# Wide attention with half of the output products issued beside the last turning, and three small loads waited for apart from a large one

## The chip, the cores and the metric

The kernel runs on one core of a Trainium2 chip, in one launch. The metric is the device time in microseconds (us) of that launch; lower is better. Engines are named as in the profile: PE (matrix products; PEld its weight loads), DVE, ACT and POOL (elementwise work), SP (which here only issues DMAs). Each engine runs its own instructions in the order in which they were written, and waits for the others by semaphores.

## What is computed

Two transformer layers over x of 16 x 64 tokens with 256 features. Layer 0 is a cross attention, a self attention with relative positions (16 heads of 64), and a quantised feed-forward part. Layer 1 is a cross attention, a self attention that mixes three attentions, and an expert feed-forward part. The change touches the two self attentions. In the reference, cut to what matters:

```python
# layer 0, self attention
q, k, v = jnp.einsum('bsx,xAnh->Abnsh', input, w)
a = jnp.einsum('bnqh,bnkh->bnqk', q + q_bias[:, None, :], k) * h ** (-0.5) + relative_causal(pos_scores)
a = softmax(where(mask, a, NEG_INF));  o = jnp.einsum('bnqk,bnkh->bqnh', a, v).reshape(b, s, n * h)
out = o @ (out_kernel * scale) + out_bias

# layer 1, self attention; _mha is a 4-head attention with its own input and output weights
causal_ctx = _mha(hidden, hidden, ca_Win, ca_bin, ca_Wout, ca_bout, 4)
ctx = ctx * (1.0 - CAUSAL_W) + causal_ctx * CAUSAL_W
meta_ctx = _mha(ctx, ctx, mc_Win, mc_bin, mc_Wout, mc_bout, 4)
ctx = ctx * (1.0 - META_W) + meta_ctx * META_W
return ctx @ Wo + bo
```

## The kernel before

The 1024 tokens are 8 tiles of 128 (TT), the 256 features 2 chunks of 128 (DC), and a PSUM bank holds 512 columns, so that a matrix of 256 features by 1024 tokens is 4 "units" of 128x512 (2 chunks by NH = 2 halves of the tokens). All is float32, and a product shows as two matmul records in the profile. The order on each engine is written by hand: a list of stages, each with a function for each engine, run one after the other. A stage's work starts as soon as its semaphores allow, so stages overlap.

`wide_attention` is used three times, as "a0" (layer 0, 8 groups of two heads, with positions), "ca" and "mc" (layer 1, 2 groups of two heads each, without). For a group g it projects q, k (`project_qk`, 4 units) and v (`project_v`), makes scores, and DVE and ACT turn them into probabilities (`softmax_head`, `exps`, `softmax_tail`). PE turns the probabilities of each of the two heads (`turn`, 4 transposes of 128x128 a head), ACT moves them out of PSUM (`move_turned`), PE multiplies them by v (`values`, 64x64 pieces), and `move_o` writes the result with its bias into the tile `out` (`o_wide` for ca and mc). In the last group nothing is left to project, and PE runs 21 dummy products there (`keep_busy`, line 80, on a tile of ones) between the `values` of group 0 and the last `turn`. In ca and mc both groups' `move_o` are on DVE, at the end.

`feature_projection` follows ca and mc: 7 dummies, a wait for all of o_wide, then for each of the 4 units two products (k = 0 and k = 1, the two groups of o_wide), then 7 dummies. ACT takes each unit out of PSUM (`take`), and DVE mixes it into `mixed` (after ca) or `k_all` (after mc). The units go by feature chunk first: m, n = divmod(u, NH). mc then starts on `mixed`, when all 4 units are done (mixed_done 4); after mc, `out_projection` starts on `k_all`, when all 4 are done (final_done 4), with 8 tiles of 128 tokens, 4 PSUM banks in a ring, and DVE adding each tile to x_tok and following it with the statistics of the next norm.

In `first_self_attention` (a0) the stage `prep` loads five tiles on SP's queue under one semaphore (`weights`): a_query, a_key and a_causal (32 KB each), a_bo (128 KB) and a_wo (the output kernel, 1 MB). POOL waits for all five, then converts a_causal (prepared 1) and goes on with a_xp and the splitting of weights and inputs. PE's unit u = 0 of group 0 waits for the first half of the features alone; from unit u = 1 it waits for `ready`: both halves of the features, prepared 1, and all five loads. The stage `scaling` (POOL) multiplies a_wo by a constant near the end of a0.

## Time and profile before

| | us |
|---|---|
| median of 3 runs | 806.11 |
| lowest, highest | 805.9, 808.93 |
| profiled execution, its own time | 806.44 |
| its span from the first to the last instruction | 804.6 |
| PE busy | 738.0 (92%) |
| DVE, ACT, POOL busy | 534.7, 401.7, 270.7 |
| mean granted TensorE clock | 0.988 |

The span lies inside the profiled execution's own time, 1.8 us shorter. The stages of the change lie, in the profile's time, at 157 to 167 us (the start of a0), 649 to 676 us (the second group of ca and its output), and 693 to 722 us (the same of mc, and the start of the last output projection).

### The profile page before, as it was taken

The numbers are of one execution on the slowest core, as the hardware profiler recorded it, in microseconds if no ns is written. First come the engines' busy times: TensorE is split into PE (matmuls) and PEld (weight loads), VectorE is DVE, ScalarE is ACT, GpSimd is POOL, SyncE is SP. The second block draws the span as 40 slices with busy tenths as digits, with TensorE's granted clock in tenths as the row PEclk, the third lists the DMA queues.
The fourth block names the chain that finished last, engine by engine and source line by source line (L and its number), as shares of the span: only waits on it lengthen the run. The fifth ranks groups of instructions, "written<-read, shape, count | busy, mean of one in ns | idle before, by whom it ended". The sixth has DMA issues, their size and how long they took to land.

```text
span 804.6 us, 19532 instructions
## 1 busy us (share of the span) xinstructions
PE 738.0 (92%) x7720; PEld 540.4 (67%) x7720; DVE 534.7 (66%) x1197; ACT 401.7 (50%) x1026; POOL 270.7 (34%) x333
## 2 busy tenths in 40 slices
PE   8899999889999997999879999999888799998997
PEld 4688888657777876847746776775455464656786
DVE  4588787815655544599856888877579852357676
ACT  3567766433333331075656777764346633334553
POOL 4656786172111600030026566611123203300451
PEclk9999999999999999999999999999989999999999
DMA  5411013020000201012301111600000000000011
GB/s 167 154 33 41 29 49 111 15 74 26 25 25 25 82 8 48 0 40 79 92 13 42 41 41 41 201 33 1 0 1 2 2 2 1 22 1 0 27 33 53
DMA packets 26051, 33.76 MB, mean 42 GB/s; under 512 B 3809, under 2 KB 17265, under 8 KB 25970
## 3 DMA queue, kind: packets, MB, share of 16 engines
q1 hardware_dynamic: 25970, 32.63, 13.1%
q8 instruction: 57, 0.93, 0.5%
q14 instruction: 24, 0.20, 0.1%
HBM read 31.55 MB, written 1.05 MB: 41 GB/s over the span
## 4 chain that ended last, share of the span: by engine, by line
PE 64%; ACT 15%; DVE 13%; issue 4%; DMA 2%; POOL 2%; SPq 0%; DVEq 0%; ACTq 0%; POOLq 0%
ACT L1p L979 7%; PE psum L1341 6%; PE psum L72 5%; PE psum L73 4%; PE psum L74 4%; PE psum L412 3%; PE psum L1312 3%; PE psum L516 3%; PE psum L891 3%; PE psum L80 3%; PE psum L1982 3%; PE psum L881 3%; PE psum L904 2%; PE psum L1326 2%; PE psum L1880 2%
## 5 line engine op out<-in xcount | busy, mean ns | idle before, releaser
L979 ACT ACTIVATE L0p<-psum,L0nm 128x256 f32<-128x256 f32 x128 | 59.0, 473 | 41.3 <-DVE L0nm L1013 41.3
L979 ACT ACTIVATE L1p<-psum,L1nm 128x256 f32<-128x256 f32 x128 | 58.9, 472 | 32.2 <-DVE L1nm L1013 32.2
L1013 DVE TENSOR_REDUCE L1nm<-psum 128x1 f32<-128x256 f32 (+1 forms) x96 | 42.8, 502 | 6.2 <-PE psum L881 6.1
L1509 DVE TENSOR_REDUCE a_nm<-psum 128x8 f32<-128x512 f32 x16 | 11.0, 685 | 53.3 <-PE psum L1375 53.3
L1013 DVE TENSOR_REDUCE L0nm<-psum 128x1 f32<-128x256 f32 (+1 forms) x96 | 42.8, 501 | 1.4 <-PE psum L881 1.4
L80 PE MATMUL psum<-ones_bf 128*128 128x512 bf16 x172 | 40.8, 390 | 1.0 <-POOL ones_bf L164 1.0
L2563 DVE SCALAR_TENSOR_TENSOR x_tok<-psum,m_prob,x_tok 128x256 f32<-128x256 f32 x64 | 26.9, 474 | 13.0 <-PE psum L74 13.0
L1266 POOL TENSOR_TENSOR a_w_high<-ahead_ctx,ones 128x512 fp32r<-128x512 f32 x7 | 9.1, 1296 | 73.8 <-DMA ahead_ctx<-in_L_attn_pos 73.8
L1341 PEld LDWEIGHTS psum<-ahead_ctx,a_xp 128*128 128x128 f32 x256 | 29.2, 192 | 6.3 <-issue 3.2
L891 PE MATMUL psum<-identity,L1p 128*128 128x128 f32 x256 | 33.2, 273 | 0.0
L891 PE MATMUL psum<-identity,L0p 128*128 128x128 f32 x256 | 33.2, 273 | 0.0
L80 PEld LDWEIGHTS psum<-ones_bf 128*128 128x128 bf16 x172 | 16.7, 100 | 21.7 <-issue 3.6
L1341 PE MATMUL psum<-ahead_ctx,a_xp 128*128 128x128 f32 x256 | 30.6, 278 | 0.0
L1462 ACT ACTIVATE a_p<-a_p 128x512 f32<-128x512 f32 x16 | 10.1, 632 | 40.1 <-DVE a_p L1511 40.1
L1500 DVE TENSOR_TENSOR a_r<-psum,a_query 128x512 f32<-128x512 f32 x32 | 19.9, 682 | 14.4 <-PE psum L1326 14.4
L516 PE MATMUL psum<-ahead_ctx,x_wk 128*128 128x256 f32 x128 | 29.3, 381 | 0.0
L891 PEld LDWEIGHTS psum<-identity,L0p 128*128 128x128 f32 x256 | 29.0, 142 | 0.3 <-issue 0.3
L891 PEld LDWEIGHTS psum<-identity,L1p 128*128 128x128 f32 x256 | 29.0, 142 | 0.3 <-issue 0.3
L1028 DVE COPY L1pt<-psum 128x512 f32<-128x512 f32 x32 | 22.1, 691 | 8.7 <-PE psum L891 6.8
L2417 POOL TENSOR_TENSOR m_up_high<-m_up_raw,ones 128x256 fp32r<-128x256 f32 x8 | 5.9, 741 | 64.2 <-PE psum L74 64.2
L1456 ACT ACTIVATE a_v<-psum 128x512 f32<-128x512 f32 x16 | 9.6, 597 | 35.4 <-PE psum L1341 35.4
L1096 POOL TENSOR_TENSOR L1ctx_high<-L1ctx,ones 128x512 fp32r<-128x512 f32 x16 | 20.4, 1275 | 18.3 <-PE psum L74 18.3
(347 smaller groups left out, 2269.2 us busy)
## 6 DMA issues: line engine op xcount, KB each, us to landing
L0ctx<-in_ctx SPq DMA_DIRECT2D x16, 256.0 KB, 2.6
ahead_ctx<-in_ctx SPq DMA_DIRECT2D x16, 256.0 KB, 2.6
L1ctx<-in_ctx SPq DMA_DIRECT2D x16, 256.0 KB, 2.6
ahead_ctx<-in_L_attn_w SPq DMA_DIRECT2D x8, 385.5 KB, 2.8
f_raw<-in_w_t SPq DMA_DIRECT2D x8, 256.0 KB, 3.3
x_tok<-in_x SPq DMA_DIRECT2D x2, 512.0 KB, 4.7
a_wo<-in_L_attn_out_kernel SPq DMA_DIRECT2D x1, 1024.0 KB, 7.1
m_up_raw<-in_L_ffn_W SPq DMA_DIRECT2D x8, 128.0 KB, 2.4
```

The source lines that it names most:

```text
L72: ins = pe.matmul(out, left[0], right[0], start=start, stop=False)
L73: ins = pe.matmul(out, left[0], right[1], start=False, stop=False)
L74: return pe.matmul(out, left[1], right[0], start=False, stop=stop)
L80: pe.matmul(c.psum[:, bank, :].rearrange("p (a n) -> p a n", n=P), c.ones_bf[:], bc(c.ones_bf[:], 1, BANK // P), start=True, stop=True)
L412: ins = pe.matmul(c.psum[:, t % ring, 0:D], feat[:, k, t * P:(t + 1) * P], weight[:, k, :], start=(k == 0), stop=(k == chunks - 1))
L516: ins = pe.matmul(bank[:, m * NKV:(m + 1) * NKV], wk[:, k, m * P:(m + 1) * P], self.ctx_t[b % self.RING][:, k, :], start=(k == 0), stop=(k ...
L881: ins = pe.matmul(c.psum[:, i, 0:NKV], q_diag[b % 2][rows, chunk, :, :].rearrange("p j q -> p (j q)"), k, start=False, stop=True)
L891: ins = pe.transpose(c.psum[:, TURN_BANK + t, i * P:(i + 1) * P], probs[n % 2][:, i, t * P:(t + 1) * P], c.identity[:])
L979: ins = act.activation(probs[slot][:, i, :], c.psum[:, i, 0:NKV], ACT.Exp, bias=neg_max[:, slot, i:i + 1], accum_out=row_sum[:, slot, i:i ...
L1013: dve.tensor_reduce(neg_max[:, n % 2, low:high], c.psum[:, low:high, 0:NKV], AX.X, ALU.max, negate=True).then_inc(max_done, 1)
L1341: ins = pe.matmul(bank[:, t * P:(t + 1) * P], x_paired[:, k, quad, parity, :], w[slot][:, 2, k, :], start=(k == 0), stop=(k == DC - 1))
L2563: ins = dve.scalar_tensor_tensor(c.x_tok[:, t, :], c.psum[:, DOWN_BANK + t % 4, 0:D], weight(t), c.x_tok[:, t, :], ALU.mult, ALU.add)
```

## The change

In a0, SP holds back the loads of a_bo and a_wo until prepared 1. POOL, DVE and PE wait for the three small loads (a count of 48) instead of all five; the stage `scaling` now waits for all.

In ca and mc (a new argument next_weight), the dummies ahead of the last `turn` go from 21 to 14. After the turning of head 0 PE waits for group 0's output and issues the k = 0 products of units 0 and 1 of the output product; after the turning of head 1 those of units 2 and 3. The `move_o` of group 0 goes from DVE to ACT, behind the exponentials of group 1. `feature_projection` keeps only the k = 1 products, one for each unit, and loses both sets of 7 dummies. Its units now go by token half first (n, m = divmod(u, DC)) in the banks 2, 3, 0, 1. mc's unit u = 0 waits for mixed_done 2 and its unit 1 for 4. The last out_projection waits for final_done 2 at tile 0 and for 4 at tile 2, with its ring of banks beginning at bank 2. Every out_projection now has a second wait at tile 2.

```diff
@@ out_projection
-    ring = 4
+    ring, first_bank = 4, 2 if feat_first else 0
...
-        for sem, value in feat_ready:
-            pe.wait_ge(sem, value)
         for t in range(TT):
+            for sem, value in {0: feat_first or feat_ready, 2: feat_ready}.get(t, ()):
+                pe.wait_ge(sem, value)
...
-                ins = pe.matmul(c.psum[:, t % ring, 0:D], feat[:, k, t * P:(t + 1) * P],
+                ins = pe.matmul(c.psum[:, (first_bank + t) % ring, 0:D], feat[:, k, t * P:(t + 1) * P],
@@ wide_attention, tensor
-        def turn(g):
+        def turn(g, beside=None):
...
                 ins.then_inc(turned, 1)
+                if beside:
+                    beside(pe, h)
...
+        def beside_turning(pe, h):
+            if next_weight is None:
+                return
+            if h == 0:
+                pe.wait_ge(o_moved, 2 * (g0 + 1))
+                early_features(c, pe, next_weight, out, (0, 1))
+            else:
+                pe.wait_ge(shifted, heads * (g0 + 2))
+                early_features(c, pe, next_weight, out, (2, 3))
...
-                        keep_busy(c, pe, UNIT_BANK, 21)
-                    turn(g)
+                        keep_busy(c, pe, UNIT_BANK, 14)
+                    turn(g, beside_turning)
@@ wide_attention, scalar
+        def move_o(g, slot):
+            act.wait_ge(v_bias_copied, g0 + g + 1)
+            for e in range(2):
+                act.wait_ge(pv_done, 2 * (g0 + g) + e + 1)
+                dst, src = output(g, e)
+                act.activation(dst, src, ACT.Identity, bias=v_bias[slot][:]).then_inc(o_moved, 1)
...
                 if more:
                     exps(g + 1)
+                if more and next_weight is not None:
+                    move_o(g, slot)
@@ wide_attention, vector
-                if late_output and last:
-                    outputs = [] if slot == 0 else [(g - 1, 0), (g, 1)]
-                else:
-                    outputs = [(g, slot)]
-                for o in outputs:
-                    move_o(*o)
+                if next_weight is None or g:
+                    move_o(g, slot)
@@ first_self_attention
         weights.dma(sp, causal32[:], dram["causal"])
+
+        sp.wait_ge(prepared, 1)
         weights.dma(sp, bo[:], bc(dram["L0_attn_out_bias"], 0, P))
         weights.dma(sp, wo[:], dram["L0_attn_out_kernel"].rearrange("(k p) n -> p k n", p=P))
+    small_loads = (weights.sem, 16 * 3)
...
-        weights.wait(pool)
+        pool.wait_ge(*small_loads)
         pool.tensor_copy(pos.causal[:], causal32[:]).then_inc(prepared, 1)
...
-             (prepared, 1), (weights.sem, weights.total)]
+             (prepared, 1), small_loads]
@@ feature_projection
+def feature_bank(u):
+    return (2, 3, 0, 1)[u]
+def early_features(c, pe, weight, xin, units):
+    for u in units:
+        n, m = divmod(u, DC)
+        pe.matmul(c.psum[:, feature_bank(u), :], weight[:, 0, m * P:(m + 1) * P], xin[:, 0, n * BANK:(n + 1) * BANK],
+                  start=True, stop=False)
...
-        keep_busy(c, pe, 3, 7)
         for sem, value in ready:
             pe.wait_ge(sem, value)
         for u in range(DC * NH):
-            m, n = divmod(u, NH)
-            for k in range(DC):
-                ins = pe.matmul(c.psum[:, u, :], weight[:, k, m * P:(m + 1) * P],
-                                xin[:, k, n * BANK:(n + 1) * BANK], start=(k == 0), stop=(k == DC - 1))
-            ins.then_inc(done, 1)
-        keep_busy(c, pe, 7, 7)
+            n, m = divmod(u, DC)
+            pe.matmul(c.psum[:, feature_bank(u), :], weight[:, 1, m * P:(m + 1) * P], xin[:, 1, n * BANK:(n + 1) * BANK],
+                      start=False, stop=True).then_inc(done, 1)
@@ second_self_attention
-        None, [(mixed_done, 4)], (10, 8), wide_tiles["mc"])
+        None, [(mixed_done, 4)], (10, 8), wide_tiles["mc"], xin_ready_first=[(mixed_done, DC)],
+        next_weight=w["mc_Wout"])
...
-    stages.append(out_projection(c, norm_use, out_use, k_all, DC, w["Wo"], weights, [(final_done, 4)], bo))
+    stages.append(out_projection(c, norm_use, out_use, k_all, DC, w["Wo"], weights, [(final_done, 4)], bo,
+                                 feat_first=[(final_done, DC)]))
```

What this does to the order of an engine is shown at three places. On PE, from ca's last turning to the end of its output product (ca_p are probabilities, ca_pt the turned ones, a_o_wide is o_wide, ones_bf the dummies' tile); before:

```order
L80 MATMUL psum<-ones_bf 128x512 x21
L1386 MATMUL psum<-identity,ca_p 128x128 [waits w_pt_moved0,w_probs_ready]
L1386 MATMUL psum<-identity,ca_p 128x128 x3
L1386 MATMUL psum<-identity,ca_p 128x128 [waits w_pt_moved1,w_probs_ready]
L1386 MATMUL psum<-identity,ca_p 128x128 x3
L1404 MATMUL psum<-ca_pt,ca_v 64x64 [waits w_o_moved,w_pt_moved1,w_pt_moved0]
L1404 MATMUL psum<-ca_pt,ca_v 64x64 x31
L80 MATMUL psum<-ones_bf 128x512 x7
L1880 MATMUL psum<-a_o_wide,a_ca_Wout 128x512 [waits w_o_moved]
L1880 MATMUL psum<-a_o_wide,a_ca_Wout 128x512 x7
L80 MATMUL psum<-ones_bf 128x512 x7
```

and after it, on the same engine and from the same turning:

```order
L1386 MATMUL psum<-identity,ca_p 128x128 [waits w_pt_moved0,w_probs_ready]
L1386 MATMUL psum<-identity,ca_p 128x128 x3
L1902 MATMUL psum<-a_o_wide,a_ca_Wout 128x512 [waits w_o_moved]
L1902 MATMUL psum<-a_o_wide,a_ca_Wout 128x512
L1386 MATMUL psum<-identity,ca_p 128x128 [waits w_pt_moved1,w_probs_ready]
L1386 MATMUL psum<-identity,ca_p 128x128 x3
L1902 MATMUL psum<-a_o_wide,a_ca_Wout 128x512 [waits w_shifted]
L1902 MATMUL psum<-a_o_wide,a_ca_Wout 128x512
L1406 MATMUL psum<-ca_pt,ca_v 64x64 [waits w_o_moved,w_pt_moved1,w_pt_moved0]
L1406 MATMUL psum<-ca_pt,ca_v 64x64 x31
L1916 MATMUL psum<-a_o_wide,a_ca_Wout 128x512 [waits w_o_moved]
L1916 MATMUL psum<-a_o_wide,a_ca_Wout 128x512 x3
```

Four of the eight products have moved ahead of the value products, and both sets of seven dummies are gone.

On ACT at the same place (ca_p the exponentials, a_inner the output product); before:

```order
L1467 ACTIVATE ca_pt<-psum 128x512 [waits w_turned] x2
L1462 ACTIVATE ca_p<-ca_p 128x512 [waits w_shifted] x2
L1467 ACTIVATE ca_pt<-psum 128x512 [waits w_turned] x2
L2034 ACTIVATE a_inner<-psum,a_cols 128x512 [waits ca_out_done] x4
L1453 ACTIVATE mc_q<-psum,mc_w 128x512 [waits w_act_units,mixed_done]
```

and after:

```order
L1479 ACTIVATE ca_p<-ca_p 128x512 [waits w_shifted] x2
L1491 ACTIVATE a_o_wide<-psum,ca_vb 128x4x128 [waits w_pv_done,w_v_bias_copied]
L1491 ACTIVATE a_o_wide<-psum,ca_vb 128x4x128 [waits w_pv_done]
L1484 ACTIVATE ca_pt<-psum 128x512 [waits w_turned] x2
L2068 ACTIVATE a_inner<-psum,a_cols 128x512 [waits ca_out_done] x4
```

Two instructions have come in between the exponentials and the last move of turned probabilities.

On SP, at the five loads of a0; before:

```order
L444 DMA a_query<-in_pos_query 128x64 [waits x_ready]
L444 DMA a_key<-in_pos_key 128x64
L444 DMA a_causal<-in_causal 128x64
L444 DMA a_bo<-in_L_attn_out_bias 128x256
L444 DMA a_wo<-in_L_attn_out_kernel 128x8x256
```

and after:

```order
L445 DMA a_query<-in_pos_query 128x64 [waits x_ready]
L445 DMA a_key<-in_pos_key 128x64
L445 DMA a_causal<-in_causal 128x64
L445 DMA a_bo<-in_L_attn_out_bias 128x256 [waits a0_prepared]
L445 DMA a_wo<-in_L_attn_out_kernel 128x8x256
```

The order is the same, with a wait ahead of the fourth load.

## Rows read from the trace of the kernel before

**Rows 1.** The page's part 4: shares of the chain that ended last.

```profile
PE 64%; ACT 15%; DVE 13%; issue 4%; DMA 2%; POOL 2%; SPq 0%; DVEq 0%; ACTq 0%; POOLq 0%
```

**Rows 2.** Chain in order of time, start of a0: start us, length us, what.

```profile
158.69 7.12 DMA a_wo<-in_L_attn_out_kernel
...
165.86 0.25 POOL a_causal L1622
...
166.36 5.39 PE psum L1312 x12
```

**Rows 3.** Timeline there: start, length, engine, line, operation, [idle before <-releaser].

```profile
157.73 0.44 SPq L444 DMA_DIRECT2D a_causal<-in_causal  x1
...
161.56 1.95 PE L1312 MATMUL psum<-xn_feat,ahead_ctx 128*128 128x512 f32 x4
161.69 0.69 DVE L310 COPY xn_feat<-psum 128x512 f32<-128x512 f32 x1 [0.24 <-PE psum L338]
...
166.33 2.27 POOL L1255 COPY a_xp<-xn_feat 128x512 f32<-128x512 f32 x4 [0.23 <-POOL a_causal L1622]
```

**Rows 4.** DMA issues by line: KB each, median us from issue to landing.

```profile
a_causal<-in_causal SPq DMA_DIRECT2D x1, 32.0 KB, 2.3
```

**Rows 5.** Chain in order of time, end of ca to mc's first product.

```profile
657.76 0.93 PE psum L1404 x64
658.69 4.64 PE psum L80 x21
663.33 0.45 PE psum L1386 x4
...
663.80 1.19 ACT ca_pt L1467 x2
...
665.11 1.20 PE psum L1404 x61
666.31 1.62 PE psum L80 x7
667.92 7.08 PE psum L1880 x16
...
676.51 7.13 PE psum L1312 x16
```

**Rows 6.** Timeline of DVE and ACT over the same stretch.

```profile
660.56 0.63 ACT L1462 ACTIVATE ca_p<-ca_p 128x512 f32<-128x512 f32 x1 [0.69 <-DVE ca_p L1511]
...
661.39 0.69 DVE L1520 TENSOR_TENSOR ca_p<-ca_p,ca_rs 128x512 f32<-128x512 f32 x1
...
662.95 0.69 DVE L1520 TENSOR_TENSOR ca_p<-ca_p,ca_rs 128x512 f32<-128x512 f32 x1
...
666.40 1.41 DVE L1530 TENSOR_SCALAR a_o_wide<-psum,ca_vb 128x512 f32<-128x512 f32 x2 [1.44 <-PE psum L1404]
...
675.04 0.69 ACT L2034 ACTIVATE a_inner<-psum,a_cols 128x512 f32<-128x512 f32 x1 [1.03 <-PE psum L1880]
...
675.76 0.69 DVE L2043 SCALAR_TENSOR_TENSOR a_mixed<-o_feat,a_inner 128x512 f32<-128x512 f32 x1 [1.02 <-ACT a_inner L2034]
```

**Rows 7.** Chain in order of time, mc's output and the last output projection.

```profile
712.49 7.08 PE psum L1880 x16
...
721.16 6.30 PE psum L412 x28
```

**Rows 8.** Timeline of PE at the end of a0.

```profile
320.33 5.85 PE L412 MATMUL psum<-a_wo,a_o 128*128 128x256 f32 x26 [1.61 <-issue]
```

**Rows 9.** Windows: length, busy PE, PEld, DVE, ACT, POOL, granted clock, DMA, GB/s.

```profile
304.40:307.80 3.40, 0.47 (x18) 0.32 (x16) 3.33 (x7) 1.26 (x2) 0.00 (x0) 1.00 0.04 16
307.80:311.20 3.40, 3.17 (x8) 2.55 (x9) 3.06 (x7) 0.00 (x0) 0.00 (x0) 0.51 0.02 5
...
320.30:324.00 3.70, 3.67 (x17) 3.29 (x18) 0.00 (x0) 0.00 (x0) 0.00 (x0) 1.00 0.02 4
...
591.20:598.00 6.80, 6.69 (x66) 3.95 (x66) 4.86 (x10) 3.51 (x9) 1.99 (x4) 0.50 0.01 2
```

More of the change, by code:

```diff
@@ L386, in wait_feat, with out_projection @@
         eng.wait_ge(sem, value)
-def out_projection(c, use, out_use, feat, chunks, weight, weights, feat_ready, bias, early=()):
+def out_projection(c, use, out_use, feat, chunks, weight, weights, feat_ready, bias, early=(), feat_first=None):
     s = Stage()
@@ L419, in vector @@
             dve.wait_ge(out_done, TT * out_use + t + 1)
-            dve.tensor_tensor(c.x_tok[:, t, :], c.psum[:, t % ring, 0:D], c.x_tok[:, t, :],
+            dve.tensor_tensor(c.x_tok[:, t, :], c.psum[:, (first_bank + t) % ring, 0:D], c.x_tok[:, t, :],
                               ALU.add).then_inc(x_ready, 1)
@@ L1170, in wide_attention @@
                    scratch_free, first_units, w_tile=None, xin_ready_first=None, banks_free=(), middle=None,
-                   before_last_turn=None, w_pos=None, split=None):
+                   before_last_turn=None, w_pos=None, split=None, next_weight=None):
     s = Stage()
@@ L1193, in wide_attention @@
     unit_dve = 4 if positions else 0
-    late_output = not positions
     v_bias = [c.sb(f"{name}_vb{i}", [P, 1], F32, scope) for i in range(2)]
@@ L1440, in tensor, with output @@
         body(groups // 2 - 1, last=True)
+    def output(g, e):
+        return (out[:, g, :].rearrange("p (q e n) -> p e q n", e=2, n=P)[:, e],
+                c.psum[:, O_BANK + e, :].rearrange("p (q n) -> p q n", n=P))
     def scalar(act, first):
@@ L1527, in move_o @@
                 dve.wait_ge(pv_done, 2 * (g0 + g) + e + 1)
-                dst = out[:, g, :].rearrange("p (q e n) -> p e q n", e=2, n=P)[:, e]
-                src = c.psum[:, O_BANK + e, :].rearrange("p (q n) -> p q n", n=P)
+                dst, src = output(g, e)
                 dve.tensor_scalar(dst, src, 1.0, v_bias[slot][:], ALU.mult, ALU.add).then_inc(o_moved, 1)
@@ L1616, in sync @@
         weights.dma(sp, causal32[:], dram["causal"])
+        sp.wait_ge(prepared, 1)
         weights.dma(sp, bo[:], bc(dram["L0_attn_out_bias"], 0, P))
         weights.dma(sp, wo[:], dram["L0_attn_out_kernel"].rearrange("(k p) n -> p k n", p=P))
+    small_loads = (weights.sem, 16 * 3)
     def gpsimd(pool):
-        weights.wait(pool)
+        pool.wait_ge(*small_loads)
         pool.tensor_copy(pos.causal[:], causal32[:]).then_inc(prepared, 1)
     def vector(dve):
-        weights.wait(dve)
+        dve.wait_ge(*small_loads)
     prep.sync, prep.gpsimd, prep.vector = sync, gpsimd, vector
     ready = [*feat_ready(c, norm_use),
-             (prepared, 1), (weights.sem, weights.total)]
+             (prepared, 1), small_loads]
     early = (2, 3)
@@ L1644, in gpsimd @@
     def gpsimd(pool):
+        weights.wait(pool)
         pool.tensor_scalar(wo[:], wo[:], out_scale, None, ALU.mult).then_inc(prepared, 1)
@@ L1887, in scalar @@
             act.wait_ge(done, u + 1)
-            move_act(act, u, c.psum[:, u, :])
+            move_act(act, u, c.psum[:, feature_bank(u), :])
     def vector(dve):
@@ L2023, in second_self_attention @@
         None, [(x_ready, TT * norm_use)], (8, 8), wide_tiles["ca"], banks_free=[(p_moved, 3 * units)],
-        middle=core.start)
+        middle=core.start, next_weight=w["ca_Wout"])
     narrow_scope.close()
@@ L2032, in move_act @@
         def move_act(act, u, bank):
-            m, n = divmod(u, NH)
+            n, m = divmod(u, DC)
             act.activation(dst[:, m, n * BANK:(n + 1) * BANK], bank, ACT.Identity, scale=factor,
@@ L2039, in move @@
         def move(dve, u):
-            m, n = divmod(u, NH)
+            n, m = divmod(u, DC)
             at = slice(n * BANK, (n + 1) * BANK)
```

## The prediction, made before the changed kernel ran

> **What bounds the kernel now.** I read the shares of the chain that ended last first. PE holds 64% of it, DMA 2% [rows 1]. So a saving counts where PE's own work gets shorter, or where PE waits. I then read the chain in order of time at the three places that the change touches.
>
> The start of a0: the chain passes through the 1 MB load of a_wo, issued at 158.69 and landed at 165.81; then POOL's conversion of a_causal, and only then PE's next product at 166.36 [rows 2]. The timeline shows what PE could have done. It had issued unit 0 at 161.56 (4 records). A float32 product of 512 columns takes about 0.87 us, as 16 records take 7.08 [rows 5], 8 products, of which some 0.1 is the start. Unit 0 is two products, so PE was free at 161.56 + 1.73 = 163.3. The other half of the features was ready at 161.69 + 0.69 = 162.38 [rows 3]. PE thus stood from 163.3 to 166.36 for data that nothing uses before the end of a0.
>
> The end of ca: the whole chain is on PE and what it waits for. Values of group 0 end at 658.69; 21 dummies run to 663.33; the last turning, ACT's two moves, the values of group 1 to 666.31; DVE's two moves of the output; the output product from 667.92 to 675.00; and mc's first product at 676.51 [rows 5]. The timeline gives the last wait: the fourth unit is taken by ACT at 675.04 (0.69) and mixed by DVE at 675.76 (0.69), to 676.45 [rows 6]. The end of mc is the same picture, its output product starting at 712.49 and the last output projection at 721.16 [rows 7]: 8.67 after that product's start, where ca has 8.59.
>
> **a0, the loads.** Removed: the wait for a_wo. Added: a wait on SP ahead of a_bo and a_wo. What is queued behind it on SP are the later groups' weights, and these wait for group 0's projections anyway. a_causal is issued at 157.73 [rows 3] and lands a median of 2.3 later [rows 4], at 160.0; POOL's conversion, 0.25 long [rows 2], ends at 160.3. What is late next for PE's unit 1 is PE itself, at 163.3. Unit 2 needs unit 0 moved by ACT, 0.69 after 163.5, so 164.2, and PE reaches it at 163.3 + 1.73 = 165.0; no new wait. Gain on PE: 166.36 - 163.3 = **3.0**. Does POOL follow? Its a_xp began at 166.33 [rows 3], bound by the load; now it begins when the features are there, 162.5, so 3.8 earlier, more than PE; the splits behind it move as far. a_wo would land about 161 + 7.1 = 168, and is used at the end of a0. The end of this range: 0, if some other wait holds PE until 166.
>
> **ca, step by step.** (1) 14 dummies for 21: 4.64 / 21 = 0.221 each [rows 5], so they end at 658.69 + 3.09 = 661.78. The turning of head 0 needs its probabilities, ready at 661.39 + 0.69 = 662.08 [rows 6]. It starts at 662.15 and takes 0.45 [rows 5], to 662.60. (2) PE then waits for group 0's output, now from ACT. ACT's second exponential ends at 660.56 + 0.63 = 661.19 [rows 6]; the trace shows no such move on ACT, the nearest is a 128x512 move with a bias out of PSUM, 0.69 [rows 6]. Two of them end at 662.6. So this wait is nearly nothing, from 0 to 0.1. (3) Two early products, 1.74, to 664.4. Head 1's probabilities are ready at 662.95 + 0.69 = 663.64 [rows 6], so its turning follows at once, to 664.85. Two more, to 666.6. ACT's moves of the turned probabilities (two in 1.19 [rows 5]) lie beside them: head 0 from 662.8, head 1 from 665.0 to 665.6. (4) The values start at 666.6; before, at 665.11 [rows 5]. They take 0.93 where they follow other products, 1.20 where they follow a wait [rows 5]; I take 1.05, to 667.65. (5) DVE's two moves and the way to PE: before 667.92 - 666.31 = 1.61 [rows 5]. So the output product starts at 669.25, 1.3 later than before. The 7 dummies that filled this wait cost nothing and their removal gains nothing. (6) Four products instead of eight: 3.5, to 672.7. (7) mc's first unit needs only the two units of the first half of the tokens. The second unit ends at 671.0; ACT's take and DVE's mix, with 0.2 and 0.03 between as at 675.00, 675.04 and 675.76 [rows 5, 6], put it at 672.6. PE gets there at 672.7. The fourth unit's mix ends at 672.7 + 1.45 = 674.2, and mc's second unit is due at 672.7 + 1.73 = 674.4. No wait. mc starts at 672.7 instead of 676.51: gain **3.8**. With 0.93 for the values and 0.86 a product it is 4.0, with 1.20 and 0.88 it is 3.5.
>
> **mc.** The same steps with the same durations. The last output projection starts when two units are mixed; its first two tiles are 4 products of 256 columns, 28 records in 6.30 [rows 7], so 0.45 each, 1.8 in all, and the wait at tile 2 is met by then as above. DVE has the mixes of units 2 and 3 ahead of its first addition, at most 0.5 late, made up before the last tile, as the first tile has no statistics behind it. Gain **3.8** (3.5 to 4.0).
>
> **What costs.** A second wait at tile 2 in every output projection: for data that are there, 0 to 0.1 each. No operation of the expert part changes, so what is gained by its start is carried to the end. The removed dummies also held up PE's activity; that is the open cost. In the trace, PE had 0.47 us of work in 304.4 to 307.8, all at clock 1.00, and then 307.8 to 311.2 at 0.51, which is 1.2 instead of 2.4 GHz; after small products and gaps near 590 it was at 0.50 for 6.8 us [rows 9]. For the new open wait there is a close row: at the end of a0, value products are followed by an uncovered wait of 1.61 us and then the output projection [rows 8], at clock 1.00 [rows 9]. That is the pattern that step 5 makes, with four dense products ahead of it. I take 0. The ends: at half clock dense work takes twice as long, so a stretch of 3.4 us loses 1.7 and one of 6.8 loses 3.4, once in ca and once in mc; below nothing too, as an existing low stretch may come out shorter by 1.7 when the work ahead of them shifts.
>
> The Trainium skill has a rule that speaks against this part: "TensorE: Matmul & The Clock Gate", section "What's actually happening", says that the throttled clock is the default and that activity releases it. By that rule the dummies were worth something and their removal is a risk; this case's trace agrees that little work is followed by 0.51 [rows 9], while the wait of 1.61 [rows 8] went unpunished.
>
> **The sum.** 3.0 + 3.8 + 3.8 = 10.6, against the profiled execution's own time of 806.44: 795.8. That execution is 0.33 above the median of the runs, 806.11, so on the median's footing **795.5**.
>
> **The rivals.**
> - *Clock falls in the uncovered waits* of ca, mc or both. For it: PE now stands some 1.6 us where it ran dummies, around small value products. Against it: rows 8 and 9 as above. One stretch of 3.4 gives 795.5 + 1.7 = 797.2; both places with 6.8 give 802.3; the middle is 799. By the skill's rule just named it would be this case that comes about.
> - *The load is not what held PE*, and another wait ends there. The inference from semaphores names a_wo, and POOL's conversion follows it within 0.1 [rows 2], which speaks against it. No gain in a0: 798.5.
> - *The early products lie on the path in full.* If ACT's moves of group 0's output are late, or ACT's move of head 1 is behind them, then the values come 3.5 after 665.11 instead of 1.5, and each of ca and mc gains 1.8 instead of 3.8: 799.5. Against it: ACT is idle from 661.19 to 663.80 [rows 5, 6].
> - *Slower.* The clock falls in ca's uncovered wait and stays low through mc, as mc's small products don't raise it. mc is 44.6 us long, from 676.51 to 721.16 [rows 5, 7], most of it PE work; if two thirds of it takes twice as long, that costs 30: 825. It decides from 22 us of dense work at half clock, where it eats the 10.6 gained, and from 30 on the kernel is slower by over 0.5%. The longest low stretch I saw is 6.8 us [rows 9].
> - *Better:* a low stretch that exists now is shortened twice: 792.1.
>
> **How the numbers follow.** The forecast has 0.62, the clock 0.18, the load 0.06, the early products 0.06, slower 0.03, better 0.05. Most of the first four lie between 792 and 800; outside fall the slower case, about half of the better one, and the far part of the clock case: together 0.13 to 0.2 with the unknown. So the range is 792.0 to 800.5. A change of 0.5% (4.0 us, about what a measurement can tell) needs 802.1 or less to be faster: the first four cases but for the far end of the clock case (0.02) and a fall of the clock on top of the second or third (0.01), and the better one: 0.94; I put 0.93, 0.04 and 0.03.
>
> **What would show it.** In the trace after: PE's product of unit 1 in a0 right behind unit 0, at 163.3, and a_wo landing near 168, with no idle on PE. In ca, four early products between the turnings, no wait of PE over 0.1 for ACT's output; values 1.5 after their old place; a wait of 1.6 with clock 1.00 behind it; four products; and mc's first product with no wait ahead. The same in mc. It would be wrong if PE waits between head 0's turning and the early products, if the clock is at 0.50 in mc or in the last output projection, or if mc's unit 1 waits for mixed_done.

## The result

| | us |
|---|---|
| changed kernel, median of 4 runs | 797.88 (795.12 to 799.3) |
| kernel before, median of 4 runs | 806.62 (805.9 to 808.93) |
| ratio, 95% interval | 0.9875, 0.9852 to 0.9898 |
| profiled execution of the changed kernel | 795.12, span 793.3 |
| changed kernel in a second series, 5 runs | 795.76; ratio 0.9853, 0.9829 to 0.9876 |

By the ratio, the kernel is faster by 1.25% in the first series and 1.5% in the second, 10 to 12 us. By the medians it is 8.7 us in the first (806.62 - 797.88) and 11.3 in the second, whose kernel before had 807.1. The forecast was 795.5, 10.6 less than the 806.11 known then.

**a0.** The timeline of the changed kernel at the start of a0 (start, length, engine, line, operation; in brackets the idle time before and what ended it). It answers to [rows 3].

```profile
159.91 0.44 SPq L445 DMA_DIRECT2D a_causal<-in_causal  x1
...
161.92 0.43 POOL L1647 CAST a_causal<-a_causal 128x64 bf16<-128x64 f32 x1 [9.90 <-DMA a_causal<-in_causal]
...
162.75 0.43 SPq L445 DMA_DIRECT2D a_wo<-in_L_attn_out_kernel  x1
...
163.74 7.11 PE L1312 MATMUL psum<-xn_feat,ahead_ctx 128*128 128x512 f32 x16
...
164.70 2.28 POOL L1255 COPY a_xp<-xn_feat 128x512 f32<-128x512 f32 x4 [2.35 <-DVE xn_feat L310]
...
170.77 1.99 PE L1326 MATMUL psum<-a_q,ahead_ctx 64*128 64x512 f32 x8
```

The four units' 16 records are one group now. Before, 4 records stood alone at 161.56 and the rest came at 166.36 [rows 2, 3]. From the first product of unit 0 to the first of the positions (L1326) it is 170.77 - 163.74 = 7.03 us; before it was 171.67 - 161.56 = 10.11. Gain 3.08. The whole place lies 2.2 us later than before in the profile's time; that goes with a stretch at half clock near 25 us, before the change's first line, of which more below.

**ca.** The chain in order of time (start, length, what). It answers to [rows 5].

```profile
658.26 0.70 DVE ca_p L1546
...
659.01 0.66 PE psum L1386 x4
659.66 1.72 PE psum L1902 x4
661.38 0.44 PE psum L1386 x4
661.82 1.72 PE psum L1902 x4
663.54 1.16 PE psum L1406 x64
...
664.74 1.42 DVE a_o_wide L1555 x2
...
666.20 3.70 PE psum L1916 x8
669.90 6.99 PE psum L1312 x16
```

The early products (L1902) stand with no wait between the two turnings and the values, and mc's first product follows the output product at once. I measure each of ca and mc as a distance in the timeline: from the first product of the scores of group 1 (L1375) to the first product of the next stage. These lines of the kernel before end the distance of a0 and start those of ca and mc:

```profile
171.67 1.99 PE L1326 MATMUL psum<-a_q,ahead_ctx 64*128 64x512 f32 x8
...
656.60 1.16 PE L1375 MATMUL psum<-ca_k,ca_q 64*64 64x64 f32 x64
...
701.20 1.16 PE L1375 MATMUL psum<-mc_k,mc_q 64*64 64x64 f32 x64
```

and those of the changed kernel:

```profile
653.46 1.16 PE L1375 MATMUL psum<-ca_k,ca_q 64*64 64x64 f32 x64
...
669.74 7.15 PE L1312 MATMUL psum<-a_mixed,mc_w 128*128 128x512 f32 x16
...
694.45 1.16 PE L1375 MATMUL psum<-mc_k,mc_q 64*64 64x64 f32 x64
...
710.77 7.14 PE L413 MATMUL psum<-a_Wo,a_k 128*128 128x256 f32 x32
```

ca: 669.74 - 653.46 = 16.28, before 676.51 - 656.60 = 19.91, so 3.63 less. mc: 710.77 - 694.45 = 16.32, before 721.16 - 701.20 = 19.96, so 3.64 less.

The waits that nothing covers now, and the granted clock behind them. Windows of the changed kernel: length, busy PE, PEld, DVE, ACT, POOL, clock, DMA, GB/s; ca's wait, its output product and what follows, then mc's.

```profile
663.30:666.20 2.90, 1.33 (x65) 1.02 (x65) 1.41 (x2) 0.00 (x0) 0.00 (x0) 1.00 0.03 6
666.20:676.50 10.30, 10.30 (x24) 4.50 (x25) 2.92 (x5) 4.81 (x7) 5.09 (x5) 1.00 0.00 0
704.20:707.20 3.00, 1.43 (x66) 1.04 (x65) 1.41 (x2) 0.00 (x0) 0.00 (x0) 1.00 0.02 5
707.20:717.00 9.80, 9.80 (x37) 6.95 (x38) 6.91 (x15) 4.23 (x6) 0.00 (x0) 1.00 0.01 2
```

The clock held at both. The three places give 3.08 + 3.63 + 3.64 = 10.35 us. The span fell by 11.3. The difference lies outside the three distances: the changed kernel lost 2.18 before a0, won 2.24 between a0 and ca (484.93 before, 482.69 after), and won 0.91 behind mc. Each of the three goes with another amount of half clock in that part. Three windows of the changed kernel:

```profile
22.90:29.70 6.80, 5.86 (x34) 4.72 (x33) 1.86 (x4) 0.02 (x1) 4.07 (x5) 0.50 0.66 230
...
307.80:311.20 3.40, 3.13 (x15) 2.80 (x16) 3.10 (x7) 0.00 (x0) 0.00 (x0) 1.00 0.02 5
591.20:598.00 6.80, 5.55 (x92) 3.42 (x86) 6.38 (x13) 4.30 (x11) 2.40 (x5) 1.00 0.00 0
```

At 22.9 to 29.7 the clock is 0.50, where the kernel before had 1.00; at 308 and 591 it is 1.00, where that had 0.51 and 0.50 [rows 9]. Behind mc the kernel before was at half clock for 6.8 us from 741.3, the changed one for 3.4 from 732.9, and both in their last 2 to 3 us. The change touches nothing near 25 or 591 us.

### The profile page after: what moved, and what is told of

The parts are those of the page before. It is cut to its first block, busy times and chain, and to the rows that moved or that the text cites. A ratio compares the mean times of both kernels' runs of the same rounds, so it can differ in the third digit from the quotient of the medians.

```text
span 793.3 us, 19448 instructions
## 1 busy us (share of the span) xinstructions
PE 725.1 (91%) x7676; PEld 534.0 (67%) x7678; DVE 532.5 (67%) x1193; ACT 404.0 (51%) x1030; POOL 271.1 (34%) x333
## 3 DMA queue, kind: packets, MB, share of 16 engines
HBM read 31.55 MB, written 1.05 MB: 41 GB/s over the span
## 4 chain that ended last, share of the span: by engine, by line
PE 62%; DVE 15%; ACT 15%; issue 4%; POOL 2%; DMA 1%; DVEq 0%; SPq 0%; ACTq 0%; POOLq 0%
ACT L1p L980 8%; PE psum L1341 6%; PE psum L72 5%; PE psum L73 4%; PE psum L74 4%; PE psum L1312 4%; PE psum L413 4%; PE psum L517 3%; PE psum L892 3%; PE psum L882 3%; PE psum L2016 3%; PE psum L905 2%; PE psum L1326 2%; PE psum L1367 2%; DVE L1nm L1014 2%
## 5 line engine op out<-in xcount | busy, mean ns | idle before, releaser
L80 PE MATMUL psum<-ones_bf 128*128 128x512 bf16 x130 | 31.9, 401 | 1.0 <-POOL ones_bf L164 1.0
L1479 ACT ACTIVATE a_p<-a_p 128x512 f32<-128x512 f32 x16 | 10.1, 632 | 40.1 <-DVE a_p L1537 40.1
L1029 DVE COPY L1pt<-psum 128x512 f32<-128x512 f32 x32 | 22.1, 691 | 8.5 <-PE psum L892 6.5
L1136 POOL TENSOR_TENSOR L0iw<-L0ri,head_halves 128x128 f32<-128x128 f32 x32 | 12.9, 402 | 40.0 <-DVE L0ri L1035 35.4
L1029 DVE COPY L0pt<-psum 128x512 f32<-128x512 f32 x32 | 22.1, 692 | 6.0 <-PE psum L892 6.0
```

The lines of the kernel that those rows point to most:

```text
L80: pe.matmul(c.psum[:, bank, :].rearrange("p (a n) -> p a n", n=P), c.ones_bf[:], bc(c.ones_bf[:], 1, BANK // P), start=True, stop=True)
L1029: dve.tensor_copy(probs_t[:, 1, :], c.psum[:, TURN_BANK + 1, :]).then_inc(pt_dve, 1)
```

## The experiments

The runs of these kernels differ by several us, much more than a step of the change, so I compare two things besides the ratio. One is the three distances named above, in the profiled execution. The other is the time at equal clock. Each execution has a span and a mean granted clock; the time at half clock is 2 x (1 - clock) x span. Over 141 executions in the 14 sets of the table, each set compared with itself, one us more at half clock goes with 0.32 us more time. I read it as less than a half because part of it falls where PE stands; no run was made to show that. The last column takes that off: 806 us at a clock of 0.989 are 17.7 us at half clock, so 5.7 less. Its means are good to 0.2 to 0.5 us by their scatter. The kernel before came to 802.3, 801.4 and 802.1 in its three series, so between series up to 0.9 can be chance or the chip. The column takes off the part of an edit that works through the clock; that part is judged by the mean time at half clock.

| kernel | runs | median us | ratio to before (interval) | a0 | ca | mc | us at clock 1.00 |
|---|---|---|---|---|---|---|---|
| before, three later series | 50 | 807.1 to 808.3 by series | | 10.11 | 19.91 | 19.96 | 801.9 |
| changed, first series | 4 | 797.88 | 0.9875 (0.9852 to 0.9898) | 7.03 | 16.28 | 16.32 | 791.9 |
| changed, again | 5 | 795.76 | 0.9853 (0.9829 to 0.9876) | 7.03 | 16.28 | 16.32 | 791.3 |
| e1 loads alone | 12 | 802.59 | 0.9934 (0.9911 to 0.9957) | 7.04 | 19.90 | 19.97 | 798.2 |
| e7 loads undone | 6 | 799.54 | 0.9902 (0.9867 to 0.9936) | 11.76 | 16.27 | 16.32 | 794.8 |
| e2 wait for all units | 6 | 799.93 | 0.9904 (0.9881 to 0.9927) | 7.03 | 17.94 | 18.04 | 795.0 |
| e3 no early products | 10 | 801.53 | 0.9939 (0.9908 to 0.9969) | 7.03 | 18.46 | 18.58 | 796.6 |
| e4 waits covered | 6 | 796.15 | 0.9855 (0.9819 to 0.9891) | 7.04 | 16.28 | 16.32 | 792.1 |
| e5 no dummies | 7 | 800.31 | 0.9901 (0.9864 to 0.9938) | 7.04 | 17.94 | 16.32 | 792.6 |
| e6 split move | 6 | 794.98 | 0.9852 (0.9823 to 0.9880) | 7.04 | 15.68 | 15.72 | 790.3 |
| e11 split move again | 5 | 796.77 | 0.9847 (0.9814 to 0.9879) | 7.04 | 15.67 | 15.72 | 790.3 |
| e10 split and cover | 6 | 796.51 | 0.9843 (0.9810 to 0.9877) | 7.04 | 15.68 | 15.73 | 790.7 |
| e8 21 dummies | 6 | 797.77 | 0.9874 (0.9842 to 0.9906) | 7.04 | 17.25 | 17.28 | 792.9 |
| e9 both moves on DVE | 12 | 804.32 | 0.9957 (0.9938 to 0.9976) | 7.03 | 20.46 | 20.40 | 797.3 |

The changed kernel at clock 1.00 is 801.9 - 791.6 (the mean of its two series) = 10.3 us under the one before; the distances add up to 10.35.

### The loads alone

Against the kernel before:

```diff
         weights.dma(sp, causal32[:], dram["causal"])
+        sp.wait_ge(prepared, 1)
...
-        weights.wait(pool)
+        pool.wait_ge(*small_loads)
...
-             (prepared, 1), (weights.sem, weights.total)]
+             (prepared, 1), small_loads]
```

> The kernel before with the loads of a0 changed alone. My theory: PE's unit 1 of a0 follows unit 0 with no wait, 3.0 to 3.1 us earlier, and the rest of a0 keeps its distances, so about 3 us less than the kernel before. Rival (another wait ends there, or the later landing of a_wo costs at the end of a0): 0 to 1 us less. The distances of ca and mc stay at those of before: 19.9 us from the scores of the second group to the next stage's first product.

The distance of a0 is 7.04, ca and mc are as before; 3.7 us less at clock 1.00, against 3.07 by the distance; the other 0.6 lies within what series differ by, and nothing here explains it. The wait for the large load was what held PE.

### The loads undone

Against the changed kernel:

```diff
-        sp.wait_ge(prepared, 1)
...
-    small_loads = (weights.sem, 16 * 3)
+    small_loads = (weights.sem, 16 * 5)
```

> The changed kernel with PE, POOL and DVE waiting for all five loads of a0 again, and SP not waiting. My theory (three independent gains): PE stands some 3 us after unit 0 as before, the rest as in the changed kernel: about 3 us more than the changed kernel, about 7 less than the kernel before. Rival (the loads gave nothing): the time of the changed kernel.

3.2 us more at clock 1.00, as expected, so the parts add up. But in this execution the distance is 11.76, and not 10.11. The timeline and the windows of this kernel there:

```profile
161.46 1.96 PE L1312 MATMUL psum<-xn_feat,ahead_ctx 128*128 128x512 f32 x4
...
165.71 0.24 POOL L1645 CAST a_causal<-a_causal 128x64 bf16<-128x64 f32 x1 [15.97 <-DMA a_wo<-in_L_attn_out_kernel]
...
166.20 7.08 PE L1312 MATMUL psum<-xn_feat,ahead_ctx 128*128 128x512 f32 x12 [2.79 <-POOL a_causal L1645]
```

```profile
163.50:166.90 3.40, 0.70 (x2) 0.49 (x3) 0.15 (x1) 0.69 (x1) 0.96 (x3) 1.00 0.19 67
166.90:170.30 3.40, 3.40 (x5) 1.21 (x4) 0.00 (x0) 0.69 (x1) 3.32 (x5) 0.55 0.02 5
```

The wait is 2.79 us, and behind it the clock is 0.55; 12 records take 7.08, where they took 5.39 in the chain of before [rows 2]. In the profiled execution of before a wait of about the same length had no such stretch behind it. So the load's wait costs 3.1 us, and in one of the two traces 1.65 more.

### The start on half of the tokens undone

Against the changed kernel:

```diff
-        None, [(mixed_done, 4)], (10, 8), wide_tiles["mc"], xin_ready_first=[(mixed_done, DC)],
+        None, [(mixed_done, 4)], (10, 8), wide_tiles["mc"],
...
-                                 feat_first=[(final_done, DC)]))
+                                 feat_first=[(final_done, 4)]))
```

> The changed kernel, but mc's first unit and the last output projection wait for all four mixed units again. My theory: after the fourth product ACT's take and DVE's mix lie open, 1.6 us less what overlaps: mc and the last output projection start 1.5 us later each, 3 us more in all. Rival (DVE or ACT is the bound there and the half start gives nothing): 0 to 0.5 us more.

The timeline of this kernel, where mc starts:

```profile
671.69 0.69 DVE L2077 SCALAR_TENSOR_TENSOR a_mixed<-o_feat,a_inner 128x512 f32<-128x512 f32 x1 [0.17 <-ACT a_inner L2068]
...
672.43 4.13 PE L1312 MATMUL psum<-a_mixed,mc_w 128*128 128x512 f32 x9 [1.50 <-DVE a_mixed L2077]
```

PE waits 1.50 for the fourth mix. The distances grow by 1.66 and 1.72, 3.4 in all, and so does the time at clock 1.00. Of each place's 3.63 this step brings 1.7.

### No early products

Against the changed kernel:

```diff
-                early_features(c, pe, next_weight, out, (0, 1))
+                pass
...
-                early_features(c, pe, next_weight, out, (2, 3))
+                pass
...
-            pe.matmul(c.psum[:, feature_bank(u), :], weight[:, 1, m * P:(m + 1) * P], xin[:, 1, n * BANK:(n + 1) * BANK],
-                      start=False, stop=True).then_inc(done, 1)
+            for k in range(DC):
+                ins = pe.matmul(c.psum[:, feature_bank(u), :], weight[:, k, m * P:(m + 1) * P],
+                                xin[:, k, n * BANK:(n + 1) * BANK], start=(k == 0), stop=(k == DC - 1))
+            ins.then_inc(done, 1)
```

> The changed kernel without the early products: all eight products stand behind the wait for the output, units still by token half, 14 dummies. My theory: values start 1.5 us sooner (no products between), the output product is 3.4 us longer, so mc starts 1.9 us later, 3.8 us more in all with the last projection. Rival (the early products are on the path in full, so that only the start on half of the tokens gained): the same time as the changed kernel.

The chain of this kernel in ca:

```profile
658.35 0.66 PE psum L1386 x4
659.01 0.95 issue
659.96 0.64 PE psum L1386 x4
...
660.62 0.61 ACT ca_pt L1484
661.23 0.34 issue
661.57 1.22 PE psum L1406 x64
...
664.29 7.13 PE psum L1917 x16
```

Without them PE stands 0.95 us between the turnings and 0.97 ahead of the values; so 3.44 of products fill 1.92 of waits, and the way from the scores to the values is longer by 1.31 only (663.54 - 653.46 = 10.08 in the changed kernel, 661.57 - 652.80 = 8.77 here). 3.44 less 1.92 is 1.52; the other 0.2 is the turning of head 1, which takes 0.64 behind a wait here and 0.44 behind products in the changed kernel. The distances are 2.18 and 2.26 longer, a little over the 1.9 expected; at clock 1.00 it is 5.0 us in all.

This kernel also has its values later than the kernel before: 8.77 after the scores in ca and 8.89 in mc (704.86 - 695.97), where that had 8.51 in both. Here both turnings follow a wait; behind the 21 dummies both ran in one go (8 records in 1.19).

### The uncovered waits covered again

Against the changed kernel:

```diff
     def tensor(pe):
+        keep_busy(c, pe, 5, 7)
         for sem, value in ready:
```

> The changed kernel with 7 dummy products put back ahead of the wait for the last output moves, in ca and in mc. My theory: they lie in a wait of 1.5 us and end with it; distances as in the changed kernel within 0.1, and the time the same, as no clock fell there. Rival (uncovered waits cost clock in other executions): median 1 to 2 us less than the changed kernel, with a higher granted clock in the runs.

The timeline of this kernel:

```profile
666.59 1.68 PE L80 MATMUL psum<-ones_bf 128*128 128x512 bf16 x7
666.77 1.41 DVE L1555 TENSOR_SCALAR a_o_wide<-psum,ca_vb 128x512 f32<-128x512 f32 x2 [4.22 <-PE psum L1406]
...
668.23 3.70 PE L1917 MATMUL psum<-a_o_wide,a_ca_Wout 128*128 128x512 f32 x8
```

The dummies end with the wait; the distances are those of the changed kernel to 0.01 us, and the time at clock 1.00 is 792.1 against 791.6. What they could bring is clock, and that the last column can't show: the mean time at half clock is 13.8 us, against 15 to 18 in the two series of the changed kernel, with some 2 to 3 us of scatter on each. The means of the device time are 796.5 here and 796.7 there. So no gain and no cost is seen, and the traces, where the clock never fell behind this wait, agree.

### No dummies ahead of the last turning

Against the changed kernel:

```diff
-                        keep_busy(c, pe, UNIT_BANK, 14)
+                        pass
```

> The changed kernel without the 14 dummies ahead of the last turning, in ca and in mc, so that PE stands some 3.4 us there. My theory: at full clock they cost nothing, as the turning waits for DVE; so distances are the same as long as the clock holds, but an idle stretch of 3.4 us is as long as the one before the low stretch at the end of a0, so the clock falls in some executions and costs 1 to 2 us at each place. Rival (the dummies do nothing for the clock): the same time as the changed kernel, clock 1.00 in both places.

ca's distance is 17.94, mc's 16.32. The timeline and windows of this kernel in ca:

```profile
660.41 1.11 PE L1386 MATMUL psum<-identity,ca_p 128*128 128x128 f32 x4 [3.45 <-DVE ca_p L1546]
661.32 3.12 PE L1902 MATMUL psum<-a_o_wide,a_ca_Wout 128*128 128x512 f32 x4
```

```profile
656.50:660.00 3.50, 0.46 (x32) 0.32 (x24) 3.36 (x7) 1.80 (x4) 0.00 (x0) 1.00 0.00 0
660.00:663.40 3.40, 2.99 (x7) 1.91 (x8) 1.84 (x4) 1.21 (x3) 0.00 (x0) 0.56 0.00 0
```

Behind a wait of 3.45 us the clock is 0.56, and two early products take 3.12 where they took 1.88. In mc the same wait (3.46) had 1.00 behind it in the same execution. So such a wait costs 1.66 us at one place and nothing at another. Over the executions, the mean time at half clock was 23.5 us, the highest of all (e9 has 23.1), against 15 to 18 of the changed kernel, and the mean device time 800.0 against 796.7. The 14 dummies do seem to earn their place; with 7 runs the difference in half clock is somewhat over two standard errors, and one trace shows the fall.

### 21 dummies instead of 14

Against the changed kernel:

```diff
-                        keep_busy(c, pe, UNIT_BANK, 14)
+                        keep_busy(c, pe, UNIT_BANK, 21)
```

> The changed kernel with 21 dummies ahead of the last turning instead of 14. My theory: head 0's probabilities are ready some 0.3 us after the 14 end, so 7 more of 0.221 push the turning and all behind it by 1.2 us at each place: distances 17.5 instead of 16.3, 2.4 us more in all at equal clock. Rival (the early products are not on the path, and have slack behind the dummies): the distance stays 16.3.

The distances are 17.25 and 17.28, 0.97 and 0.96 more (1.2 expected); 1.3 more at clock 1.00. In the kernel before, the same 21 ended at 663.33, 1.25 after head 0's probabilities, but head 1's were ready only at 663.64 [rows 5, 6], so that little was behind them. With products behind each turning, the first one is on the path.

### Group 0's output moved by DVE

Against the changed kernel:

```diff
@@ scalar
-                if more and next_weight is not None:
-                    move_o(g, slot)
@@ vector
-                if next_weight is None or g:
-                    move_o(g, slot)
+                if next_weight is None:
+                    move_o(g, slot)
+                elif g:
+                    move_o(g - 1, 1 - slot)
+                    move_o(g, slot)
```

> The changed kernel with the output moves of group 0 on DVE behind the probabilities of group 1, as in the kernel before, instead of on ACT. My theory: PE's first early products wait for DVE, which starts these moves 0.8 us after head 0's turning is done and takes 1.4, so 2.3 us more at each place: distance 18.6, of the 3.6 us that each place gained 1.3 are left. Rival (PE has other slack, or ACT's part is worth nothing): 0 to 1 us more.

The timeline and windows of this kernel:

```profile
660.60 1.40 DVE L1553 TENSOR_SCALAR a_o_wide<-psum,ca_vb 128x512 f32<-128x512 f32 x2
662.06 3.22 PE L1903 MATMUL psum<-a_o_wide,a_ca_Wout 128*128 128x512 f32 x4 [2.22 <-DVE a_o_wide L1553]
```

```profile
658.60:662.00 3.40, 0.91 (x6) 0.42 (x4) 3.33 (x6) 0.60 (x1) 0.00 (x0) 1.00 0.00 0
662.00:665.40 3.40, 3.34 (x6) 1.45 (x7) 0.01 (x1) 0.00 (x0) 0.00 (x0) 0.60 0.00 0
```

The wait of 2.22 us is as expected, but the distances are 20.46 and 20.40, not 18.6: the clock fell behind it at both places (the products took 3.22 instead of 1.88). The wait alone would make 16.28 + 2.22 = 18.50, which is the distance with no early products (18.46); the other 2.0 goes with the fall of the clock. So the early products with these moves on DVE lose all of what they gain, at full clock too. They need the two moves done early, which ACT does here. DVE doing them ahead of group 1's probabilities was not tried.

### The last move split between ACT and DVE

Against the changed kernel:

```diff
@@ scalar
-        def move_o(g, slot):
+        def move_o(g, slot, parts=(0, 1)):
             act.wait_ge(v_bias_copied, g0 + g + 1)
-            for e in range(2):
+            for e in parts:
...
-                if more and next_weight is not None:
-                    move_o(g, slot)
+                if next_weight is not None:
+                    move_o(g, slot, (0, 1) if more else (0,))
@@ vector
-            for e in range(2):
+            for e in range(2) if next_weight is None else (1,):
```

> The changed kernel with the last output move split: ACT moves one of the two banks while DVE moves the other, where DVE moved both in a row. My theory: the wait between the values and the output product falls from 1.5 to 0.8 us, so 0.7 us less at each of two places, 1.3 us less in all. Rival (ACT and DVE slow each other on PSUM, or the second bank is done later): no gain.

The timeline of this kernel:

```profile
662.54 0.69 ACT L1491 ACTIVATE a_o_wide<-psum,ca_vb 128x512 f32<-128x512 f32 x1 [2.27 <-PE psum L1406]
662.61 0.75 DVE L1555 TENSOR_SCALAR a_o_wide<-psum,ca_vb 128x512 f32<-128x512 f32 x1 [4.28 <-PE psum L1406]
663.41 3.70 PE L1916 MATMUL psum<-a_o_wide,a_ca_Wout 128*128 128x512 f32 x8 [0.97 <-DVE a_o_wide L1555]
```

The two moves lie beside each other, the wait falls from 1.57 to 0.97, the distances to 15.68 and 15.72: 0.60 less at each place, 1.3 less at clock 1.00. This execution had a granted clock of 1.00 throughout and took 790.14, the fastest of all.

> The split last move once more, on the chip of the others of this set. Distances 15.7 us at both places again; at equal granted clock 1.2 us less than the changed kernel, 11.5 less than the kernel before.

Again 15.67 and 15.72, and 790.3 at clock 1.00. By the ratios alone (0.9852 and 0.9847 against 0.9853) it can't be told from the changed kernel. By the distances it is 1.2 us faster in both traces. At equal clock it is 11.1 and 11.8 under the kernel before of its own series, where the changed kernel is 10.1 under: 1.0 and 1.7, each good to about 0.5. It is the best version here, by a little.

### The split with three dummies

Against the split version:

```diff
     def tensor(pe):
+        keep_busy(c, pe, 5, 3)
         for sem, value in ready:
```

> The split last move with 3 dummies in the wait of 0.9 us that is left ahead of the output product. My theory: distances as with the split alone, 15.7 us, and the same time at the same granted clock; the three dummies end with the wait. Rival (they keep the clock up over executions): median 1 us or more under the split alone, with a higher mean clock.

15.68 and 15.73; 790.7 at clock 1.00, nothing gained; the mean time at half clock is 17.2 us, against 13.8 and 18.8 of the two series without them. It agrees with the covered waits above: covering a wait of 1 to 1.6 us brought nothing here.

### The changed kernel again

> The changed kernel once more, unaltered. If what differs between its executions (795.1 to 799.3) is where the low stretches of the clock fall, then the distances of a0, ca and mc are the same as in its first trace within 0.1 us wherever the clock is 1.00, while the low stretches lie at other places and the time goes with the mean granted clock. Rival: distances differ with the clock at 1.00 too.

The three distances are the same to 0.01. The low stretches are partly others: both executions have one of 6.8 us from about 22.5, and one from about 732.5 (3.4 us in the first, 6.8 here). Two windows of this execution:

```profile
589.50:596.00 6.50, 6.50 (x66) 3.76 (x70) 4.52 (x9) 3.41 (x8) 2.05 (x4) 0.50 0.00 0
...
664.00:667.30 3.30, 1.74 (x66) 1.02 (x64) 1.41 (x2) 0.00 (x0) 0.00 (x0) 1.00 0.02 5
```

At 589.5 it is at 0.50, where the first execution was at 1.00 near 591. The same program falls there in one execution and not in another, so what the clock does at a place is not fixed by the program alone. Nor is it anywhere: in the 14 traces nearly all stretches at half clock lie near 25 (6 traces), near 308 (9), near 591 (6), between 724 and 749 (10) or in the last 3 us. The others stand behind the waits of the experiments: one in the loads undone, one without dummies, two with the moves on DVE.

## Why the prediction was right, and where it was off

**The load.** As predicted: PE's unit 1 follows unit 0 at once, gain 3.08 for 3.0. a_causal landed 2.0 after its issue, the conversion took 0.43 instead of 0.25, both hidden. a_wo was issued at 162.75 and landed 7.0 later; its first reader, `scaling`, starts at 271.1. What I missed is that this wait, too, could lower the clock: I took its price as 3.0, and in the execution with the loads undone it was 4.7.

**ca and mc.** All steps came in the predicted order, with no wait where none was expected. The size of each was 3.63 for 3.8. By the steps: the turning of head 0 took 0.66 and not 0.45, because 0.45 is the time of one that follows other products, and this one follows a wait; the values took 1.16 for my 1.05; the wait behind them was 1.50, from 664.70 to 666.20, where I had 1.61; the four products 3.54 to the next stage's first (669.74 - 666.20) for 3.5. Counted from the scores, the values came 1.57 later than in the kernel before (predicted 1.5), the output product 1.42 later (1.3), and the wait at its end is gone (predicted too). The experiments split it: the start on half of the tokens is worth 1.7, the early products 2.2. That is 0.2 more than 3.63 in ca and 0.3 more than 3.64 in mc. The traces show where it goes: with no early products the values come 0.26 and 0.38 later than in the kernel before, which the rest of the edit costs when nothing fills the waits around the turnings. So the early products with all that came for their sake are worth 1.9 to 2.0 at each place (3.63 less 1.66, 3.64 less 1.72). The kernel without early products but with the old 21 dummies was not run.

**Group 0's move on ACT.** The row of another move (0.69) was the right price: two took 1.25. PE's wait for it was nil.

**The clock.** The forecast was that the uncovered wait of 1.6 us would do no harm, from the row at the end of a0 [rows 8, 9]. That held: in none of the eight traces that leave this wait of 1.5 uncovered in ca and mc, 16 places, did the clock fall behind it, and covering it brought nothing that could be seen. Longer ones are another matter: waits of 2.22, 2.79 and 3.45 us were followed by half clock at 4 of 5 places of these experiments (e9 in ca and in mc, e7, e5 in ca, not e5 in mc), and the load's wait in the trace of before was not. The Trainium skill's rule that activity releases the throttle ("TensorE: Matmul & The Clock Gate", section "What's actually happening") agrees with this case's trace at those four places and not at the other two long waits; the 16 with the wait of 1.5 show that not every missing activity is punished. Where the clock fell in front of dense work on the path, 3.4 us at half clock cost 1.65 and 1.66 (the loads undone, no dummies), more than the mean of 0.32 a microsecond.

**The sum.** 10.6 was predicted; the distances say 10.35, the time at equal clock 10.3, the first series 8.7 in its medians and 10.1 by its ratio. So each place was sized to 0.2. The 2.4 us between 795.5 and 797.88 are not in the steps of the change. The four executions have clocks of 0.992, 0.990, 0.987 and 0.986 at spans of 793.3, 795.3, 797.4 and 796.7; in the second series, with 0.986 to 0.994, the median was 795.76. The existing low stretches stand in the prediction only as a chance of being shorter, by 1.7 or twice that; there was no term for their growing or moving. They move the time of one kernel by over 5 us from execution to execution (before: 803.74 to 811.71 in one series), and a median of three or four runs carries that. That the median fell inside the range, which was widened for the uncovered waits, owes something to that width and not only to the steps. The rival "slower" and the rival "not the load" are excluded by the distances; "the early products in full on the path" too, as the values came 1.57 and not 3.5 later.

## What to carry to other kernels

Look for waits on one semaphore that counts small, early data and large, late data together; the chain names the large one, and the fix is free if its consumer is far off. Half of an accumulation can be issued as soon as its operand is there, but it gains only the waits that it fills, and only if the operand is moved out in time: here 3.44 us of products filled 1.92 of waits with the moves on an idle engine, and with the moves behind other work on a busy one all was lost. Where the time of a kernel changes by more than the edit from run to run, compare distances between two instructions in the traces, and the times at equal clock, before the medians; but judge an edit that works through the clock by the clock itself, as equal clock hides it.

## What the runs showed of the hardware

The same program at the same place had half clock in one execution and full clock in another (near 591 us), and so had two places with the same work and the same wait within one execution (3.45 and 3.46 in ca and mc). One microsecond at half clock goes with 0.32 us of time in this kernel, so the clock explains most of the spread of a kernel's runs: the standard deviation of one kernel's executions is 0.9 to 3.7 us as measured and 0.4 to 1.2 at equal clock. What decides at a given place whether the clock falls stays open: these runs have lengths of waits and results, not the cause.
